# A fused four-layer cross-attention kernel as one straight chain: barriers and loop gone, setup reordered, other engine orders

## The chip, the cores and the metric

The kernel runs on one core of a Trainium2 chip. The metric is the device time of one execution in microseconds (us), as the median of several executions. PE is TensorE, DVE VectorE, ACT ScalarE, POOL GpSimd, and SP is SyncE, whose queue issues nearly all DMAs.

## The reference

32 independent batches, each with x of 100x128 and a context of 1444x128, go through four layers one after the other. Cut to what matters:

```python
# L0: memory token from the pooled context, rope, 16 heads of 64, masked softmax, feed-forward
pooled = rms_norm(ctx.mean(axis=1), w) @ to_mem_tokens_w        # the context enters only through its mean
x = x + softmax(mask(rope(q) @ rope(k).T)) @ v @ to_out_w;  x = x + silu(g) * a @ ff_w2 + ff_b2
# L1: 16 heads of 8, queries x, keys and values from the 1444 rows of the context
x = layernorm(x + softmax(q @ k.T / sqrt(8)) @ v @ Wo.T + bo)
# L2: self-attention on ln(x), cross-attention on the context (16 heads of 8), geglu feed-forward
x = attention(ln1(x), ln1(x)) + x;  x = attention(ln2(x), ctx) + x;  x = geglu(ln3(x)) + x
# L3: one head of 128 against the raw context
x = x + softmax(x @ ctx.T) @ ctx
```

## The kernel before, in words

**Pipeline over batches.** The work of one batch is cut into 14 streams (`LAGS`, L61): `local` (layer L0) for batch s in step s, the preparation and key maxima of the first long attention (`prep1`, `stacks1`, `maxima1`) for batch s-1, the attention itself with the self-attention behind it (`cross1`, `pv1`, `keys2`) for s-2, the second long attention (`queries2`, `stacks2`, `values2`, `maxima2`, `cross2`, `pv2`) for s-3, and `final` (its output, the feed-forward and L3) for s-4. One step of the pipeline (an iteration) so works on five batches. There are 36 iterations: four that fill (`fill0` to `fill3`), 28 full ones (`loop`), four that drain (`drain1` to `drain4`).

**Order within an iteration.** Each engine runs the streams' instructions merged into one sequence by `merged` (L1176): every step of a stream yields a tick, and `place` (L1172) turns the tick into a place by interpolation in the table `PLACES[kind][engine][stream]` (L124 to L1155). A place only decides which instruction stands ahead of which on its engine. An engine is never reordered at run time: what stands behind a waiting instruction waits too. On SP this holds for DMA issues.

**Long attentions.** Keys and queries are split into three bf16 parts (`qhi`, `qmid`, `qlo`, `khi`, ...), written to memory by SP (`park_queries` L1437, `park_keys` L1451, the tensors `q_parts` and `k_parts`) and read back stacked (`stack_queries` L1446, `stack_keys` L1458) into `q_stack` and `k_stack`. PE computes the row maxima's scores `rowmax` (L1635), which DVE reduces to `mx` (L2219), and the scores `unit` (L1675), which ACT exponentiates to `prob` (L2016); PE then multiplies by the values, `pv_acc` (L1692). Both attentions share `k_stack`, the buffers `qhi`, `qmid`, `qlo` and two banks of `rowmax` and of `unit`.

**Chains.** `chain` (near L2580) puts several iterations into one block. Inside a chain, engines run from one iteration into the next with semaphore waits alone. At its end the last iteration closes its streams (`closing`), all semaphores are cleared behind a barrier of all engines (`all_engine_barrier`, L2588), and the next chain starts. There are 9 chains: one for the four fills, seven passes through a hardware loop (`Fori`) of four full iterations each (`CHAIN`, L119), one for the four drains:

```python
chain(*[(f"fill{start}", ...) for start in range(PRE)])
with nc.Fori(0, (B - PRE) // CHAIN, hint_back_edge=True) as r:
    chain(*[("loop", {stream: r * CHAIN + (PRE + n - lag) ...}) for n in range(CHAIN)])
chain(*[(f"drain{end}", ...) for end in range(1, PRE + 1)])
```

**Setup.** A block of its own (L1308 to L1339) goes ahead of the first chain: SP issues 27 DMAs for all weights and constants and waits for the last, DVE clears `pv` and sets the ones rows of `k_stack`, POOL clears `kbd` and `q_stack` and sets `v_aug` to one. Only then does `fill0` load `x` (L1480) and the transposed context `ctxT` (L1481) of the first batch. In `local`, ACT sums `ctxT` (L2023) for the pooled mean; PE (L1598), DVE and POOL make the memory token of it; PE then projects with `w_qkv` (L1736).

## Time and profile before

| what | value |
|---|---|
| median of 3 runs | 3795.87 us (3789.72 to 3796.15) |
| the profiled execution | 3799.29 us |
| its span, first to last instruction | 3797.5 us |
| PE busy | 3450.6 us (91% of the span) |
| DVE busy | 3065.5 us (81%) |
| ACT busy | 2608.1 us (69%) |
| POOL busy | 1422.1 us (37%) |
| mean granted TensorE clock | 0.975 of 2.4 GHz |

The profile is one execution. Busy time is summed per engine; the time of a matmul is modelled at its end, so a PE that reads as busy may still have slack. The rows further down come from the whole page, from lists of waits (who waited, for whom), from timelines (instructions in order of time) and from tables of busy time in given stretches.

### The profile page before, as it was taken

The numbers are of one execution on the slowest core, as the hardware profiler recorded it, in microseconds if no ns is written. First come the engines' busy times: TensorE is split into PE (matmuls) and PEld (weight loads), VectorE is DVE, ScalarE is ACT, GpSimd is POOL, SyncE is SP. The second block draws the span as 40 slices with busy tenths as digits, with TensorE's granted clock in tenths as the row PEclk, the third lists the DMA queues.
The fourth block names the chain that finished last, engine by engine and source line by source line (L and its number), as shares of the span: only waits on it lengthen the run. The fifth ranks groups of instructions, "written<-read, shape, count | busy, mean of one in ns | idle before, by whom it ended". The sixth has DMA issues, their size and how long they took to land. (4 is left out here: it accounts for less than half of the span.)

```text
span 3797.5 us, 116816 instructions
## 1 busy us (share of the span) xinstructions
PE 3450.6 (91%) x44960; PEld 2427.1 (64%) x44960; DVE 3065.5 (81%) x6918; ACT 2608.1 (69%) x5697; POOL 1422.1 (37%) x2026
## 2 busy tenths in 40 slices
PE   3789999989999899989999899998999989998987
PEld 2456666666666666666666666666666666666654
DVE  2678888888888888878888788887888888887863
ACT  1456777767777777767777677776777777776663
POOL 2543443433444333344343344333344433334210
PEclk9989999999999999999999999999999999999997
DMA  2243334434334344433444433444433434343432
GB/s 81 63 98 109 85 98 119 113 106 111 103 88 111 108 113 108 114 85 99 119 113 109 109 103 79 119 109 106 112 103 92 107 108 113 105 121 89 101 93 45
DMA packets 229122, 386.27 MB, mean 102 GB/s; under 512 B 120294, under 2 KB 129240, under 8 KB 228428
## 3 DMA queue, kind: packets, MB, share of 16 engines
q1 hardware_dynamic: 228556, 378.63, 37.8%
q8 instruction: 367, 6.01, 0.7%
q14 instruction: 199, 1.63, 0.2%
HBM read 300.72 MB, written 77.53 MB: 100 GB/s over the span
## 5 line engine op out<-in xcount | busy, mean ns | idle before, releaser
L2016 ACT ACTIVATE prob<-unit 128x400 f32<-128x400 f32 x3072 | 1425.0, 504 | 598.7 <-PE unit L1675 578.2
L2219 DVE TENSOR_REDUCE mx<-rowmax 128x1 f32<-128x481 f32 (+3 forms) x2496 | 1544.5, 649 | 163.4 <-PE rowmax L1635 153.8
L1675 PE MATMUL unit<-q_stack,k_stack 128*128 128x200 bf16 x6144 | 916.2, 254 | 103.1 <-PEq L2588 53.9
L1635 PE MATMUL rowmax<-khi,q_rows 128*128 128x481 bf16 (+3 forms) x2496 | 861.2, 374 | 62.4 <-DVE mx L2219 42.1
L1675 PEld LDWEIGHTS unit<-q_stack,k_stack 128*128 128x128 bf16 x6144 | 511.9, 99 | 492.2 <-issue 222.0
L1692 PE MATMUL pv_acc<-prob,v_aug 128*9 128x100 f32 x24576 | 628.1, 250 | 5.6 <-issue 2.8
L1692 PEld LDWEIGHTS pv_acc<-prob,v_aug 128*9 128x9 f32 x24576 | 503.7, 91 | 109.3 <-issue 64.5
L1635 PEld LDWEIGHTS rowmax<-khi,q_rows 128*128 128x128 bf16 (+1 forms) x2496 | 244.9, 101 | 316.3 <-DVE mx L2219 253.6
L2488 POOL TENSOR_TENSOR kf<-kf,khi 128x481 f32<-128x481 f32 (+1 forms) x192 | 212.5, 1107 | 363.9 <-ACT kf L1974 357.1
L2032 ACT ACTIVATE rope_b<-bank_l 32x404 f32<-32x404 f32 x512 | 254.9, 498 | 30.9 <-PE bank_l L1736 18.9
L2514 POOL TENSOR_TENSOR wide<-rope_a,rope_b 128x100 f32<-128x100 f32 x256 | 101.5, 397 | 366.0 <-DVE rope_b L2323 353.7
L2492 POOL TENSOR_TENSOR klo<-kf,kmid 128x481 bf16<-128x481 f32 (+1 forms) x192 | 212.0, 1104 | 15.4
L2519 POOL TENSOR_TENSOR kbd<-rope_a,rope_b 64x101 f32<-64x101 f32 x512 | 202.7, 396 | 40.1
L2531 POOL TENSOR_TENSOR sm<-sm,stat_local 100x468 f32<-100x468 f32 x128 | 123.7, 966 | 149.0 <-DVE stat_local L2340 148.7
L2471 POOL TENSOR_TENSOR stat_queries<-stat_queries,minus_half 100x1 f32<-100x1 f32 x32 | 17.6, 549 | 386.9 <-DVE stat_queries L2163 386.9
L2525 POOL TENSOR_TENSOR sm<-sm,stat_local 100x468 f32<-100x468 f32 x128 | 123.7, 966 | 85.8 <-DVE stat_local L2328 81.8
L1736 PEld LDWEIGHTS bank_l<-xnT,w_qkv 128*128 128x128 f32 x1024 | 135.2, 197 | 30.2 <-issue 13.5
L2561 POOL TENSOR_TENSOR sm<-sm,stat_cross 100x400 f32<-100x400 f32 x128 | 107.2, 857 | 109.1 <-DVE stat_cross L2395 109.1
L1736 PE MATMUL bank_l<-xnT,w_qkv 128*128 128x101 f32 x1024 | 137.7, 279 | 9.9 <-DVE rope_a L2321 9.6
L2001 ACT ACTIVATE pv<-pv_acc 9x400 f32<-9x400 f32 x128 | 63.4, 495 | 115.7 <-PEq L2588 68.2
L1985 ACT ACTIVATE v_aug<-bank_s 128x512 f32<-128x512 f32 (+1 forms) x192 | 108.1, 563 | 45.6 <-PE bank_s L1611 44.8
L1750 PE MATMUL bank_l<-kbd,wide 128*100 128x234 f32 x512 | 126.4, 370 | 6.0 <-DVE sm L2337 4.8
(197 smaller groups left out, 5852.8 us busy)
## 6 DMA issues: line engine op xcount, KB each, us to landing
k_stack<-k_parts SPq DMA_DIRECT2D x1536, 90.2 KB, 3.3
ctxT<-in_ctxT SPq DMA_DIRECT2D x160, 722.0 KB, 5.3
k_parts<-khi SPq DMA_DIRECT2D x64, 361.0 KB, 2.7
k_parts<-kmid SPq DMA_DIRECT2D x64, 361.0 KB, 3.4
k_parts<-klo SPq DMA_DIRECT2D x64, 361.0 KB, 3.9
ctxN<-in_ctx_main SPq DMA_DIRECT2D x32, 704.0 KB
q_stack<-q_parts SPq DMA_DIRECT2D x768, 12.5 KB
q_stack<-mrow SPq DMA_DIRECT2D x128, 0.8 KB
```

The source lines that it names most:

```text
L1635: mm(rowmax[0:w, (n + L) % 2, 0:cw], flat[:, t * P:t * P + w], kpart[L, "hi"][:, at:at + cw], start=True, stop=True).then_inc(*up(f"max{L} ...
L1675: last = mm(unit[:, u % 2, i * 2 * T:(i + 1) * 2 * T], k_stack[:, p, at:at + P], qs[:, 2 * p * T:2 * (p + 1) * T], start=True, stop=True)
L1692: last = mm(pv_acc[32 * j:32 * j + VW, g * T:(g + 1) * T], v_aug[L][:, c, VW * h:VW * (h + 1)], prob[ring(L, u)][:, j * T:(j + 1) * T], st ...
L1736: last = mm(bank("qk", n)[:, (2 * i + j) * W:(2 * i + j + 1) * W], w_qkv[:, at + p * P:at + (p + 1) * P], xnT[:], start=True, stop=True)
L1750: last = mm(bank("score0", g)[0:T, i * 2 * KEYS0:(i + 1) * 2 * KEYS0], qT0[:, p, :], kbd0[:, p].rearrange("p j k -> p (j k)"), start=True, ...
L2016: nc.scalar.activation(prob[ring(L, u)][:], unit[:, u % 2, 0:GROUP * T], ACT.Exp, scale=scale).then_inc(*up(f"prob{L}", 1))
L2032: last = nc.scalar.activation(rope_b[into, n % 2], bank("qk", n)[out_of, 0:4 * W].rearrange("p (i w) -> p i w", i=2), ACT.Copy)
L2219: v.tensor_reduce(mx[L][0:w, t, s:s + 1], rowmax[0:w, (n + L) % 2, 0:K_CUTS[s][1]], AX.X, ALU.max).then_inc(*up(f"max{L}_read", 1))
L2488: g.tensor_tensor(f, f, hi, ALU.subtract).then_inc(*up(f"k{L}_r", 1))
L2492: g.tensor_tensor(lo, f, mid_, ALU.subtract).then_inc(*up(f"k{L}_lo", 1))
L2519: g.tensor_tensor(kbd0[q, p, j, 0:W], ra[q, W:2 * W], rb[q, W:2 * W], ALU.add).then_inc(*up("roped", 1))
L2525: g.tensor_tensor(d, d, by_head(sta[0:T, 32 + 4 * n:36 + 4 * n]), ALU.mult).then_inc(*up("prob0", 1))
```

## The change

It makes these edits:

1. The loop and the chains go. All 36 iterations form one chain, so one barrier is left, at the end. The kind of each iteration (`fill0`, ..., `loop`, ..., `drain4`) still selects its table. Addresses that depended on the loop's register are constants.
2. The setup block issues 9 DMAs: `x` of the first batch, six small constants, `ctxT` of the first batch, `w_qkv`. It waits only for the six. The other 17 loads and the two of `kbd` stand on SP's queue in `fill0`; PE waits for `w_qkv` ahead of its first projection and for the rest ahead of the first `score0`.
3. DVE sets the ones rows of `k_stack`, and POOL clears `q_stack` and sets `v_aug`, in `fill0` behind the softmax of `local` (tick 42). PE, ACT and SP wait for that before they first use these buffers.
4. `PLACES` is another table for `fill1` to `fill3`, `loop` and the drains.

```diff
-CHAIN = 4
@@ PLACES["loop"]["sync"] and ["tensor"], two streams of each
-            "prep1": ([0.2, 12, 50, 58], [3.262, 22.15, 54.296, 61.496]),
+            "prep1": ([0.2, 12, 50, 58], [6.844, 41.2, 50.2, 57.4]),
-            "cross1": ([14], [21.55]),
+            "cross1": ([14], [59.2]),
@@ setup
+        constants = [
+            (cols[:], a["cols"]), (ident[:], a["c_ident"]), (ones_mean[:], a["c_mean"]), (w_mem[:], a["w_mem"]),
+            (cos2[:], a["c_cos"]), (sin2[:], a["c_sin"]),
+        ]
             @block.sync
             def _(sp):
-                for dst, src in loads:
-                    sp.dma_start(dst, src).then_inc(loaded, 16)
...
-                sp.wait_ge(loaded, 16 * (len(loads) + 2))
+                sp.dma_start(x0[:], a["x"][0]).then_inc(sems["x0_in"], 16)
+                for dst, src in constants:
+                    sp.dma_start(dst, src).then_inc(early, 16)
+                sp.dma_start(ctxT["local"][:], a["ctxT"][0]).then_inc(sems["ctxT_local_in"], 16)
+                sp.dma_start(w_qkv[:], a["w_qkv"]).then_inc(qkv_loaded, 16)
+                sp.wait_ge(early, 16 * len(constants))
...
-                nc.vector.memset(k_stack[KROWS:P], 1.0)
...
-                for L in (1, 2):
-                    nc.gpsimd.memset(q_stack[L][:], 0.0)
-                    nc.gpsimd.memset(v_aug[L][:], 1.0).then_inc(ones_set, 1)
@@ local of SP, PE, DVE and POOL
+                    if first:
...
+                        for dst, src in loads:
+                            sp.dma_start(dst, src).then_inc(loaded, 16)
...
+                            if first:
+                                pe.wait_ge(qkv_loaded, 16)
...
+                        if first and g == 0:
+                            pe.wait_ge(loaded, 16 * (len(loads) + 2))
...
+                    if first:
+                        v.memset(k_stack[KROWS:P], 1.0).then_inc(key_ones_set, 1)
...
+                        for L in (1, 2):
+                            g.memset(q_stack[L][:], 0.0).then_inc(queries_cleared, 1)
+                            g.memset(v_aug[L][:], 1.0).then_inc(ones_set, 1)
@@ the end of xattn_program
-        chain(*[(f"fill{start}", {stream: start - lag for stream, lag in LAGS.items() if lag <= start}) for start in range(PRE)])
-        with nc.Fori(0, (B - PRE) // CHAIN, hint_back_edge=True) as r:
-            chain(*[("loop", {stream: r * CHAIN + (PRE + n - lag) for stream, lag in LAGS.items()}) for n in range(CHAIN)])
-        chain(*[(f"drain{end}", {stream: B - 1 + end - lag for stream, lag in LAGS.items() if lag >= end}) for end in range(1, PRE + 1)])
+        kinds = [f"fill{n}" for n in range(PRE)] + ["loop"] * (B - PRE) + [f"drain{n}" for n in range(1, PRE + 1)]
+        chain(*[(kind, live(step)) for step, kind in enumerate(kinds)])
```

**The order on SP at the start of a full iteration.** The first rows of an iteration in the queue of SP, before. Line 1487 is the context for `prep1`, 1480 and 1481 are `local`'s inputs, 1572 to 1574 the inputs of `final`, 1437 parks query parts, of the second attention first and of the first attention in the last rows; 1531 is the context for `cross1`:

```order
L1487 DMA ctxT<-in_ctxT 128x1444
L1480 ISA
L1480 DMA x<-in_x 100x128
L1481 ISA
L1481 DMA ctxT<-in_ctxT 128x1444
L1572 ISA
L1572 DMA ctxT<-in_ctxT 128x1444
...
L1437 DMA q_parts<-qlo 128x100
L1446 DMA q_stack<-q_parts 8x8x100 x12
L1458 DMA k_stack<-k_parts 16x2x1444 x6
L1531 ISA
L1531 DMA ctxT<-in_ctxT 128x1444
```

The same place now (1492 and 1493 are `local`'s inputs, 1438 the parking, 1499 the context for `prep1`, 1584 that of `final`, 1453 parks the keys of the first attention, 1543 is the context for `cross1`):

```order
L1492 DMA x<-in_x 100x128
L1493 DMA ctxT<-in_ctxT 128x1444
L1438 DMA q_parts<-qhi 128x100
L1438 DMA q_parts<-qmid 128x100
L1438 DMA q_parts<-qlo 128x100
L1499 DMA ctxT<-in_ctxT 128x1444
L1584 DMA ctxT<-in_ctxT 128x1444
L1585 DMA ctxN<-in_ctx_main 128x1408
...
L1453 DMA k_parts<-klo 128x1444
L1543 DMA ctxT<-in_ctxT 128x1444
```

The query parts of the second attention have moved ahead of three of the four large loads, and the context for `cross1` has moved from ahead of the first attention's parking to behind its keys.

**The order on DVE in fill0, and on SP in the setup.** DVE behind the softmax of `local`, now (2369 is the residual x1, which reads PE's `out0`):

```order
L2346 TENSOR_REDUCE stat_local<-sm 100x4
L2347 RECIPROCAL stat_local<-stat_local 100x4
L2366 MEMSET k_stack 32x11552
L2369 TENSOR_TENSOR x<-bank_l,x 100x128
```

The write of `k_stack` now stands between the last softmax sums and the residual; before it was the second instruction of the setup. And the head of SP's queue now:

```order
L1323 DMA x<-in_x 100x128
L1325 DMA cols<-in_cols 128x13
L1325 DMA ident<-in_c_ident 128x128
L1325 DMA ones_mean<-in_c_mean 128x128
L1325 DMA w_mem<-in_w_mem 128x128
L1325 DMA cos<-in_c_cos 128x202
L1325 DMA sin<-in_c_sin 128x202
L1326 DMA ctxT<-in_ctxT 128x1444
L1327 DMA w_qkv<-in_w_qkv 128x3072
```

`x` and `ctxT` of the first batch were 28th and 29th in the queue, behind the wait for all loads; now they are first and eighth.

## Rows read from the trace of the kernel before

**Rows 1.** The page: busy time of each engine, and granted clock and DMA in 40 slices

```profile
PE 3450.6 (91%) x44960; PEld 2427.1 (64%) x44960; DVE 3065.5 (81%) x6918; ACT 2608.1 (69%) x5697; POOL 1422.1 (37%) x2026
PEclk9989999999999999999999999999999999999997
```

**Rows 2.** Timeline of SP: the store of a batch's output in three iterations

```profile
686.36 0.32 SPq L1577 DMA_DIRECT2D out<-x  x1
796.95 0.33 SPq L1577 DMA_DIRECT2D out<-x  x1
914.88 0.33 SPq L1577 DMA_DIRECT2D out<-x  x1
```

**Rows 3.** The barrier's waits, over the whole span; then one place in PE's timeline

```profile
PE unit L1675 <- PEq L2588: 53.9, 8, 7.8
```

```profile
798.46 0.27 PE L1593 MATMUL bank_s<-ident,mxm 128*3 128x128 f32 x1 [0.25 <-DVE mxm L2230]
806.01 0.84 PE L1675 MATMUL unit<-q_stack,k_stack 128*128 128x200 bf16 x4 [7.27 <-PEq L2588]
```

**Rows 4.** Tables of stretches: busy time of each engine in three iterations inside a chain; then 20 us of one

```profile
core 0: us, PE busy (x) PEld busy (x) DVE busy (x) ACT busy (x) POOL busy (x), PEclk, DMA share, GB/s
467.00:577.50 110.50, 105.16 (x1410) 74.55 (x1409) 95.86 (x219) 81.60 (x180) 44.22 (x63) 1.00 0.41 108
577.50:687.70 110.20, 103.97 (x1399) 73.43 (x1398) 94.22 (x212) 80.84 (x177) 44.20 (x63) 1.00 0.41 107
687.70:798.30 110.60, 105.26 (x1411) 74.62 (x1409) 96.21 (x220) 81.23 (x178) 44.20 (x63) 1.00 0.42 108
...
577.50:587.50 10.00, 8.33 (x140) 5.30 (x138) 8.04 (x25) 7.90 (x19) 1.28 (x3) 1.00 0.75 248
587.50:597.50 10.00, 8.22 (x143) 5.18 (x136) 8.19 (x22) 5.94 (x13) 1.33 (x3) 1.00 0.53 185
```

**Rows 5.** Lists of waits, whole span: us in total, times, longest us

```profile
PE bank_c L1593 <- DVE xs_cross L2170: 29.2, 29, 1.2
PE bank_s L1593 <- DVE qf L2200: 12.9, 13, 2.4
DVE qf L2200 <- DMA q_parts<-qlo: 18.2, 17, 2.7
```

**Rows 6.** Start: timelines of SP, ACT, PE, the first 22.9 us, and two DMAs' sizes

```profile
0.74 0.41 SPq L1312 DMA_DIRECT2D ident<-in_c_ident  x1
1.21 0.42 SPq L1312 DMA_DIRECT2D ones_mean<-in_c_mean  x1
...
23.27 0.35 SPq L1481 DMA_DIRECT2D ctxT<-in_ctxT  x1
```

```profile
27.54 1.41 ACT L2023 ACTIVATE ctxT<-ctxT 128x1444 f32<-128x1444 f32 x1 [3.36 <-DMA ctxT<-in_ctxT]
```

```profile
32.28 2.00 PE L1736 MATMUL bank_l<-xnT,w_qkv 128*128 128x101 f32 x8 [0.34 <-DVE xnT L2315]
```

```profile
0.00:22.90 22.90, 0.00 (x0) 0.00 (x0) 10.43 (x6) 0.00 (x0) 7.59 (x10) 1.00 0.75 234
```

```profile
ctxT<-in_ctxT SPq DMA_DIRECT2D x160, 722.0 KB, 5.3
...
w_qkv<-in_w_qkv SPq DMA_DIRECT2D x1, 1536.0 KB
```

**Rows 7.** Timelines of DVE and POOL: the memsets of the setup, and DVE's gap in fill0

```profile
3.73 9.69 DVE L1324 MEMSET k_stack<- 32x11552 bf16 x1 [2.44 <-issue]
```

```profile
3.73 1.54 POOL L1339 MEMSET v_aug<- 128x1728 f32 x1
```

```profile
83.87 0.29 DVE L2348 TENSOR_TENSOR x<-bank_l,x 100x128 f32<-100x128 f32 x1 [13.25 <-PE bank_l L1776]
```

**Rows 8.** Timelines of SP and PE in a full iteration: cross1's context, its reader

```profile
711.30 0.36 SPq L1531 DMA_DIRECT2D ctxT<-in_ctxT  x1
...
747.14 0.46 SPq L1451 DMA_DIRECT2D k_parts<-klo  x1
```

```profile
762.41 1.00 PE L1604 MATMUL bank_s<-ctxT,wkv 128*128 128x482 f32 x2
```

More of the change, by code:

```diff
@@ L505 @@
[L505 to L509 removed]
[12 rows of a table removed]
[L522 to L555 removed]
+                [94.07]),
@@ L984 @@
                  108, 108.95, 109.9, 110.85],
[4 rows of a table removed]
[4 rows of a table added]
             "values2": (
                 [42, 43.55, 45.1],
[1 row of a table removed]
[1 row of a table added]
             "keys2": (
                 [98.7, 100.7, 102.7],
[1 row of a table removed]
[1 row of a table added]
+        },
+        "vector": {
+            "final": (
[32 rows of a table added]
+        },
+        "gpsimd": {
+            "queries2": (
+                [0.2],
+                [3.091]),
+            "final": (
+                [1.2],
+                [10.812]),
+            "prep1": (
+                [13, 47, 49, 51],
+                [12.738, 15.786, 18.691, 30.992]),
+            "cross1": (
+                [58, 61, 73, 74.8, 76.6, 78.4],
+                [52.901, 55.647, 75.139, 79.451, 81.297, 88.011]),
+            "keys2": (
+                [99.5, 101.5, 103.5],
+                [72.233, 82.209, 85.11]),
+        },
+    },
+    "drain2": {
+        "sync": {
+            "final": (
+                [0.3, 37],
+                [2.602, 80.974]),
+            "cross1": (
+                [14],
+                [4.402]),
+            "queries2": (
+                [5],
+                [5.257]),
+            "stacks2": (
+                [7, 12.5, 24, 30, 35.5, 47],
+                [9.145, 16.345, 19.945, 33.468, 34.068, 37.668]),
+            "maxima2": (
+                [22.55, 36.5, 50.45, 64.4],
+                [32.868, 42.491, 54.635, 61.944]),
+            "keys2": (
+                [105],
+                [72.965]),
+        },
+        "tensor": {
[14 rows of a table added]
+            "final": (
[32 rows of a table added]
+        },
+        "scalar": {
+            "final": (
[27 rows of a table added]
         },
@@ L1307, in xattn_program @@
         ]
+        for name in ("x0_in", "ctxT_local_in"):
+            sems[name] = ctx.enter_context(nc.semaphore(name))
         with nc.Block() as block:
@@ L1353, in iteration @@
             before = dict(ended)
+            first = list(batches) == ["local"]
             def sem(name):
@@ L1479, in local @@
                     was(sp, "keys2", "k2", 3)
-                    sp.dma_start(x0[:], a["x"][b]).then_inc(*up("x0_in", 16))
-                    sp.dma_start(ctxT["local"][:], a["ctxT"][b]).then_inc(*up("ctxT_local_in", 16))
+                    if first:
+                        up("ctxT_local_in", 16)
+                        up("x0_in", 16)
+                        for dst, src in loads:
+                            sp.dma_start(dst, src).then_inc(loaded, 16)
+                        for j in range(2):
+                            sp.dma_start(kbd0[64 * j:64 * j + 64, :, j, T + 1:KEYS0],
+                                         a["pm_k"][64 * j:64 * j + 64]).then_inc(loaded, 16)
+                    else:
+                        sp.dma_start(x0[:], a["x"][b]).then_inc(*up("x0_in", 16))
+                        sp.dma_start(ctxT["local"][:], a["ctxT"][b]).then_inc(*up("ctxT_local_in", 16))
                 def prep1():
@@ L2536, in local @@
                     normalised(3)
+                    if first:
+                        for L in (1, 2):
+                            g.memset(q_stack[L][:], 0.0).then_inc(queries_cleared, 1)
+                            g.memset(v_aug[L][:], 1.0).then_inc(ones_set, 1)
+                        pool_eng.wait_ge(ones_set, 2)
+                        for L in (1, 2):
+                            last_ones = v_aug[L][:, NC - 1, :].rearrange("p (h w) -> p h w", w=VW)[:, :, DH]
+                            g.tensor_copy(last_ones, col("tail_mask").to_broadcast([P, H])).then_inc(tails_set, 1)
                     yield 60
```

301 lines of the change are left out of this document (129 added, 172 removed), and 751 rows, old and new, of the table PLACES.

## The prediction

> **What bounds the kernel now.** I read the busy shares first: PE is busy for 91% of the span, DVE for 81%, ACT for 69% [rows 1]. PE is the engine to beat, but a share that is averaged over start, body and seams doesn't say where its other 9% go. So I cut the span into stages. The store of a batch's output comes once per iteration: from 686.36 to 796.95 are 110.6 us, from 796.95 to 914.88 are 117.9 us [rows 2]. The first interval lies inside a chain, the second holds the end of one. In the list of waits, PE waits for the barrier 8 times, 53.9 us in all; one of these holes is seen in its timeline, where PE has nothing from the transposition at 798.46 until the scores at 806.01, an idle time of 7.27 us, which is the whole of 117.9 - 110.6 [rows 3]. So nothing of a hole is won back later.
>
> Inside a chain PE is nearly full. Three iterations take 110.5, 110.2 and 110.6 us, with PE busy for 105.16, 103.97 and 105.26, DVE for some 95 and ACT for some 81; (331.3 - 314.4) / 3 leaves 5.6 us of idle PE in each [rows 4]. Over half of it is in the first 20 us of an iteration, where PE is busy for 8.33 and 8.22 of 10 us. There the list of waits has a cause that can be removed: DVE waits 17 times, 18.2 us in all, for the parking of `qlo` before it may overwrite `qf`'s parts, and PE behind it 13 times, 12.9 us. Another, PE's wait for `xs_cross`, comes 29 times with 29.2 us [rows 5].
>
> **The change, part by part.**
>
> *One chain.* It removes eight of nine barriers; the ninth ends the program in both. PE's waits for them are 53.9 us, and since the longer store interval showed that a hole counts in full, the term is **-54 us**. The bounds are narrow: seven seams at 7.3 and a shorter one, so 50 to 58, the upper end if the crowd of loads right behind a barrier costs something on top. Addresses that are constants take some register instructions off SP, on no path that I see: nothing.
>
> *The setup.* Before, 27 DMAs were issued and awaited; `ctxT` of the first batch went out at 23.27, its reader on ACT started at 27.54 and PE's first projection at 32.28 [rows 6]. Now it is the eighth issue. At 0.47 us an issue (0.74 to 1.21) it goes out near 0.74 + 7 x 0.47 = 4.0 us. Before, 27.54 - 23.27 = 4.3 us passed from issue to reader; about 450 KB are ahead of it now, for which I add 1 us. ACT starts near 9.3 instead of 27.54: **-18 us**. The new wait of PE for `w_qkv` comes at 32.28 - 18 = 14 us; up to it 450 + 722 + 1536 KB have to land, 2.7 MB, at the 234 GB/s of the old setup 11.6 us, so near 12.5 us. It is hidden by a small margin only. If it isn't, the gain is 14; if DMAs run faster with fewer in flight, it is 20. The 19 other loads follow on SP in `fill0`, some 9 us of issue, and PE asks for them only at `score0`, over 20 us after its first projection. Queued behind that wait are only `local`'s own steps. Nothing for them.
>
> *The moved memsets.* The one of `k_stack` takes 9.69 us on DVE. It now stands ahead of the residual in `fill0`, where DVE was idle for 13.25 us waiting for PE's `out0` [rows 7]. The cover is 3.6 us larger than the work, so it costs nothing; without that cover it would delay all that follows by up to 9.7 us once. POOL's four memsets (two of 1.54 us and two a little shorter) were done beside DVE's in the setup, the first from the same 3.73 on as DVE's [rows 7]: neither held the other up, and so I count them at nothing again. The Trainium skill, "SBUF — State Buffer", section "SBUF: two separate sides", says that VectorE in a two-port mode and GpSimd lock a shared pair of ports against each other for a whole instruction. By that rule 9.7 + 5.9 = 15.6 us would stand in the gap of 13.25, and the sum would be up to 2.4 us worse; the two memsets of the trace that overlap speak against it here.
>
> *The order of the 28 full iterations.* This is the term with the least support, and it is multiplied by 28. The queue of SP puts the second attention's query parts ahead of three large loads. The wait for them on PE is 12.9 / 28 = 0.5 us an iteration and should go. The `xs_cross` wait, 1.0 us an iteration, is a chain DVE, POOL, DVE, PE with about as much PE work ahead of it as before; I leave it. Of the remaining 5.6 - 0.5 - 1.0 = 4.1 us I take half: on PE `local`'s first projections and `final`'s feed-forward stand earlier, in the stretch that is poorest in work, which gives an in-order PE something to do while rows of maxima wait for DVE. So 0.5 + 2.0 = 2.5 us, **-70 us** in all, an interval of 108.1 us. The ends are all of the idle time, 5.6 us (-157), and, as no reason excludes a loss, one new wait as long as `xs_cross`'s, +1.0 us (+28).
>
> *The partial iterations.* They are eight, work is the same, and the new tables can save or cost about one such wait each: nothing, with 8 us to each side.
>
> The sum is 54 + 18 + 70 = 142 us. The profiled execution took 3799.3 us, which gives 3657; it stood 3.4 us above the median, so **3654 us**, 3.7% less. A measurement of this kernel tells about 0.2%, some 8 us, from no change.
>
> **The rivals.**
>
> *The order gives nothing* (interval 110.6). For it: DVE has 95 us of work in 110, so PE may only swap one wait for another; PE's idle time is spread over many waits of 0.3 us. Against it: the one clear stall is taken away. 3796 - 54 - 18 = 3724 us. Chance 0.17.
>
> *The order takes nearly all idle time*, 4.5 us an iteration. For it: PE reads as fully busy in parts of the iteration, and the seams of iterations are now all alike, so one table fits all of them. 3796 - 72 - 126 = 3598 us. Chance 0.18.
>
> *A load comes late in every iteration, and the kernel is slower.* The context for `cross1` was issued at 711.30; now it stands behind the first attention's key parking, whose last issue was at 747.14, ready to be read 5.3 us after its own issue, near 753. Its reader, the first key piece of the second attention, was on PE at 762.41 [rows 6, 8]. The slack falls from 46 us to some 9. If the keys are parked later than before and the reader comes earlier, PE stands still at that matmul with `unit` and `rowmax` behind it. The point from which this decides, with no gain from the order, is 72 / 28 = 2.6 us of wait an iteration, that is a shift of 12 us between the two; at 3.5 us the time is 3796 - 72 + 98 = 3822 us. Chance 0.03.
>
> *The single chain isn't what it says*: longer code could stall the fetch of instructions. Every iteration already begins with a branch to a block of its own, and inside a chain no hole is seen there. Chance 0.02, at an added 1 us an iteration 3682 us, inside the range.
>
> **How the numbers follow.** The forecast has 0.60, with 3625 to 3690 as its own range (50 to 58 for the seams, 14 to 20 for the start, 1.3 to 3.4 us an iteration for the order). The range reaches to both rivals beside it, 3595 to 3730, and leaves out the slower one and what goes below. Faster: 0.60 + 0.17 + 0.18 + 0.02 = 0.97; the slower rival keeps 0.03, of which I give a little to no change: 0.96, 0.01, 0.03.
>
> **What would show it.** In the new profile the waits for the barrier on PE should be gone but for the last, and all 27 intervals between stores in the full iterations alike, near 108. The granted clock should be 1.00 without a break through the body. ACT's sum of `ctxT` should start near 9 us, the first projection near 14 without a wait for `w_qkv`. DVE's memset should end before `out0`. The wait of `qf` for the parking of `qlo` should vanish from the list. The forecast is wrong if intervals stay at 110.6 (the order gave nothing), if they are over 113 with PE waiting for `ctxT`, or if PE's first projection comes after 18 us.

## The result, and the profile after

The changed kernel takes **3581.9 us** (median of 4, 3580.0 to 3584.1) against 3793.9 for the kernel before (one run more than in the table above): ratio 0.944, 95% interval 0.943 to 0.946. That is 212 us less; the forecast was 142 less, and 3582 lies below its range. The page of the profiled execution (span 3582.0 us), its rows of busy time and of the granted clock:

```profile
PE 3381.0 (94%) x44960; PEld 2436.5 (68%) x44960; DVE 3010.9 (84%) x6916; ACT 2620.7 (73%) x5697; POOL 1417.4 (40%) x2028
PEclk8889999999999999999999999999999999999997
```

PE issues as many matmuls as before, yet its busy time fell by 70 us [rows 1]. Three stretches of one iteration each, with the columns of rows 4:

```profile
422.30:528.10 105.80, 102.93 (x1408) 75.25 (x1407) 93.51 (x218) 81.78 (x179) 44.06 (x63) 1.00 0.43 111
528.10:633.00 104.90, 102.04 (x1400) 74.39 (x1399) 92.62 (x216) 80.87 (x177) 43.89 (x63) 1.00 0.46 113
1057.40:1162.70 105.30, 102.43 (x1402) 74.77 (x1401) 92.96 (x216) 81.23 (x178) 44.06 (x63) 1.00 0.42 110
```

An iteration lasts (105.8 + 104.9 + 105.3) / 3 = 105.3 us where 110.4 stood [rows 4]. PE is idle for 2.9 us of it and was for 5.6; the other 2.3 us came out of its *busy* time, 102.5 against 104.8. The 27 intervals between the stores of the full iterations lie between 104.2 and 107.1 us, 105.77 on average. In the kernel before they lay between 108.9 and 118.6, 112.34 on average: 117.8 for the six that hold a seam (the end of a chain with its barrier), 110.8 for the others.

The list of waits of PE, whole span:

```profile
PE unit L1688 <- ACT prob L2035: 46.2, 114, 1.4
PE bank_c L1605 <- DVE xs_queries L2189: 14.2, 29, 1.9
...
PE rowmax L1647 <- DVE mx L2238: 10.0, 29, 1.0
...
PE bank_s L1605 <- DVE junk_final L2289: 8.6, 29, 0.8
```

The waits for the barrier, for `xs_cross` and for `qf` [rows 3, 5] are gone; the one for `xs_queries` is new. The start, from the timelines of SP, ACT and PE [rows 6]:

```profile
3.98 0.43 SPq L1326 DMA_DIRECT2D ctxT<-in_ctxT  x1
4.45 0.43 SPq L1327 DMA_DIRECT2D w_qkv<-in_w_qkv  x1
```

```profile
8.12 1.41 ACT L2042 ACTIVATE ctxT<-ctxT 128x1444 f32<-128x1444 f32 x1 [0.90 <-DMA ctxT<-in_ctxT]
```

```profile
12.86 2.00 PE L1751 MATMUL bank_l<-xnT,w_qkv 128*128 128x101 f32 x8 [0.34 <-DVE xnT L2334]
```

ACT's sum starts 19.4 us earlier, PE's first projection too (32.28 to 12.86), and what it waits for last is DVE's `xnT`, not the weights. DVE around the moved write [rows 7]:

```profile
53.67 9.69 DVE L2366 MEMSET k_stack<- 32x11552 bf16 x1 [2.46 <-issue]
64.46 0.29 DVE L2369 TENSOR_TENSOR x<-bank_l,x 100x128 f32<-100x128 f32 x1 [1.10 <-PE bank_l L1793]
```

2.46 + 9.69 + 1.10 = 13.25 us is the old gap to the hundredth: the write is inside it.

### The profile page after: what moved, and what is told of

It is laid out like the page before. It is cut to its first block, busy times and chain, and to the rows that moved or that the text cites. A ratio compares the mean times of both kernels' runs of the same rounds, so it can differ in the third digit from the quotient of the medians.

```text
span 3582.0 us, 116410 instructions
## 1 busy us (share of the span) xinstructions
PE 3381.0 (94%) x44960; PEld 2436.5 (68%) x44960; DVE 3010.9 (84%) x6916; ACT 2620.7 (73%) x5697; POOL 1417.4 (40%) x2028
## 4 chain that ended last, share of the span: by engine, by line
PE 77%; DVE 13%; ACT 6%; issue 2%; POOL 1%; DMA 0%; SPq 0%; DVEq 0%; ACTq 0%; POOLq 0%
PE pv_acc L1705 13%; PE rowmax L1647 13%; PE unit L1688 12%; PE bank_s L1623 5%; DVE mx L2238 4%; PE bank_s L1616 4%; PE bank_l L1767 3%; PE bank_l L1751 3%; PE bank_c L1852 3%; PE bank_s L1955 2%; PE bank_s L1940 2%; ACT prob L2035 2%; ACT rope_b L2051 2%; PE bank_s L1922 2%; PE bank_l L1793 2%
## 5 line engine op out<-in xcount | busy, mean ns | idle before, releaser
L1688 PE MATMUL unit<-q_stack,k_stack 128*128 128x200 bf16 x6144 | 881.0, 250 | 58.9 <-ACT prob L2035 46.2
L1647 PE MATMUL rowmax<-khi,q_rows 128*128 128x481 bf16 (+3 forms) x2496 | 842.0, 373 | 14.9 <-DVE mx L2238 10.0
L1688 PEld LDWEIGHTS unit<-q_stack,k_stack 128*128 128x128 bf16 x6144 | 517.6, 98 | 363.6 <-ACT prob L2035 151.0
L2590 POOL TENSOR_TENSOR sm<-sm,stat_cross 100x400 f32<-100x400 f32 x128 | 107.2, 857 | 110.4 <-DVE stat_cross L2416 110.4
L2492 POOL TENSOR_TENSOR stat_local<-stat_local,minus_half 100x1 f32<-100x1 f32 x64 | 35.2, 550 | 217.5 <-DVE stat_local L2182 217.5
```

Of the source, the lines that this page charges most:

```text
L1647: mm(rowmax[0:w, (n + L) % 2, 0:cw], flat[:, t * P:t * P + w], kpart[L, "hi"][:, at:at + cw], start=True, stop=True).then_inc(*up(f"max{L} ...
L1688: last = mm(unit[:, u % 2, i * 2 * T:(i + 1) * 2 * T], k_stack[:, p, at:at + P], qs[:, 2 * p * T:2 * (p + 1) * T], start=True, stop=True)
```

## The experiments

Of a table, the diffs below show the entries around the edit, on one line each (first the ticks of a step, then its places). The tables of orders have the kinds `fill`, `loop` and `drain`. "The old loop table" is the one for full iterations, out of the kernel before, put into the changed kernel. In kernels with tables put together in this way, the tables take fewer lines, so a line of the changed kernel has a number lower by 712 in most of them (L1688 is L976) and one of the kernel before lower by 707. The interval is the mean between stores in the full iterations, in the profiled execution. Edits of a table touch the full iterations alone; edits of the program's steps (half_mx_new and half_mx_old, dup_new and dup_old, half_mended, and the added wait of old_pool_wait and old_mended) also act in the partial ones.

| kernel | median us | ratio to before, 95% | interval us |
|---|---|---|---|
| after | 3581.9 | 0.943 to 0.946 | 105.77 |
| old_tables | 3712.2 | 0.976 to 0.979 | 110.43 |
| old_loop | 3708.8 | 0.975 to 0.979 | 110.25 |
| before_newloop | 3645.4 | 0.959 to 0.962 | 107.18 |
| loop_sp_old | 3735.1 | 0.982 to 0.986 | 111.55 |
| sp_old_x_first | 3648.9 | 0.960 to 0.964 | 108.11 |
| old_park_first | 3697.1 | 0.973 to 0.977 | 109.77 |
| half_mx_new | 3572.6 | 0.940 to 0.944 | 105.78 |
| half_mx_old | 3677.8 | 0.967 to 0.973 | 109.52 |
| chain2 | 3839.0 | 1.010 to 1.015 | 114.08 |
| chain28 | 3737.8 | 0.983 to 0.986 | 110.49 |
| old_xs_late | 3727.2 | 0.981 to 0.985 | 110.76 |
| dup_new | 3636.6 | 0.957 to 0.961 | 107.54 |
| dup_old | 3749.8 | 0.986 to 0.991 | 111.34 |
| old_pool_wait | 3686.9 | 0.970 to 0.973 | 109.42 |
| old_mended | 3673.6 | 0.967 to 0.969 | 108.90 |
| new_qo_late | 3594.8 | 0.946 to 0.949 | 106.20 |
| half_mended | 3631.9 | 0.957 to 0.960 | 107.67 |
| new_pv_late | 3596.0 | 0.948 to 0.950 | 106.33 |

### Which part brings what

**old_tables**: the changed kernel, with every table as before.

```diff
-            "local": ([0], [0.415]),
+            "local": ([0], [3.862]),
...
```

> The changed kernel (one chain, new setup) with every table of PLACES as before. Theory A (the seams are worth 54 us, the start 19, the rest is the order of the full iterations): 3794 - 54 - 19 = 3721 us, interval between stores 110.7 us, ratio 0.981. Rival B (the chain itself made the iterations faster, since a loop and its registers are gone): interval near 106 us with the old tables too, so near 3590 us.

**old_loop**: the same for the kind `loop` alone, so the partial iterations keep their new tables.

```diff
-            "cross1": ([63, 65, 66.5], [72.284, 74.178, 76.643]),
+            "cross1": ([63, 65, 66.5], [77.341, 79.22, 83.072]),
...
```

> The changed kernel with the old table for the 28 full iterations alone; fills and drains keep the new ones. Theory A: 4 us below the run with all old tables, 3717 us, interval 110.7 us. Rival C (the tables of the partial iterations matter, through what they hand over to the body): more than 12 us below it.

**before_newloop**: the kernel before, chains and setup as they were, with the new table for full iterations.

```diff
-            "cross1": ([63, 65, 66.5], [77.341, 79.22, 83.072]),
+            "cross1": ([63, 65, 66.5], [72.284, 74.178, 76.643]),
...
```

> The kernel before, chains, loop and setup kept, with the new table for its full iterations alone. Theory A (the order works by itself): interval inside a chain 105.8 us, at a seam 113.0 us, 3794 - 28 x 4.9 = 3657 us, ratio 0.964. Rival D (the new order needs the unbroken chain): interval above 107.5 us, 3700 us or more.

One chain and the new setup are worth 3793.9 - 3712.2 = 82 us; the tables of the partial iterations 3712.2 - 3708.8 = 3 (under what can be told); the order of the full iterations 3708.8 - 3581.9 = **127 us**, 4.5 in each of 28. Putting a single stream or a single engine other than SP back to the old order of full iterations wasn't tried. The parts are not independent: in the kernel before, the new loop table alone brings 148 us, since its seams are cheaper with it. PE's waits for the barrier add up to 27.2 us there and to 53.9 with the old table, and an interval that holds a seam is 5.2 us longer than the others, and 7.1 with the old table.

Over all 27 intervals, from old_loop to the changed kernel, PE's idle time falls from 5.6 to 2.9 us an iteration and its busy time from 104.7 to 102.9: 2.7 and 1.8 us, the 4.5 of the order. To see in front of which steps the time went, I added up, for all of PE's instructions between the first and the 28th store, the time from the start of the one before to its own start. The most of it went in front of `rowmax` (16.04 to 13.92 us an iteration), `unit` (26.68 to 24.80), `xs_cross` (1.44 to 0.21) and `hT_final` (2.55 to 1.71). Some came back in front of `xs_queries` (0.10 to 0.67) and `junk_final` (0.09 to 0.53). This says where PE gains, not why.

**chain2, chain28**: the kernel before with 14 chains, and with one, in place of seven for its full iterations.

```diff
-CHAIN = 4
+CHAIN = 2
```

> The kernel before with a barrier after every second full iteration instead of every fourth (CHAIN = 2): seven barriers more, nothing else. Measured so far: start and eight seams together are 84 us (old_tables against before), of which the start is 19.4, so a seam would be 8.1. Theory G (the price of a seam is 8.1 to 8.4 us: 7.1 in the interval that holds it, the rest spread over the following iterations): 3794 + 7 x 8.3 = 3852 us, intervals alternately near 110.8 and 118. Rival H (a seam costs only the 7.3 us of its hole, and the rest of the 84 us is something else that the single chain brings): 3845 us. Rival I (the restarts get worse the more often they come, because the granted clock falls at each): over 3860.

> The kernel before with one chain for all 28 full iterations (CHAIN = 28): six barriers less, addresses still from registers. With 6.4 us a seam, as seven barriers more cost 45 us: 3794 - 38 = 3756 us, intervals all near 110.8. If a seam costs 8.1, as the 84 us of start and seams together would have it: 3745. If intervals come out at 110.4, as in the single chain with the old tables, the register-made addresses cost nothing and the rest was the iterations behind a seam; at 110.8 it is the addresses.

Seven seams more cost 45 us, 6.4 each; six less save 59 (3797.0 in the runs beside it), 9.9 each. Both came out below the times expected for them, and the two prices don't meet within their intervals (5.3 to 8.0 and 8.8 to 10.9). A part of this is the profile of the kernel before, which has its first store at 465.6 us where chain2 and chain28 have 460.2 and 459.4 with the same start; between the first and the 28th store a seam costs 6.7 and 8.4 us. Nor do the kernels differ in seams alone: a collision that is described below and costs 0.8 us shows in 23 of the 28 full iterations of the kernel before, in 16 of chain2 and in 28 of chain28. Why the prices differ isn't settled. Over both, 104 us for 13 seams give 8.0; old_tables gives another reading, 82 less the 19.4 of the start, 62 us for eight seams, 7.8 each.

What a seam costs beside its hole is seen in part. An interval that holds one is 7.1 us longer than the others, with 5.6 us more idle PE and 1.4 us more busy PE: of the 7.3 us of the hole a part is won back, and longer work comes on top. Stretches of the kernel before around the seam of rows 3, then the scores `unit` in the second and in the third of them:

```profile
798.00:806.00 8.00, 0.49 (x3) 0.09 (x2) 1.10 (x7) 0.22 (x1) 0.00 (x0) 0.81 0.39 144
806.00:810.00 4.00, 3.44 (x17) 2.26 (x17) 2.50 (x8) 3.20 (x9) 0.55 (x1) 0.52 0.77 239
810.00:814.00 4.00, 3.52 (x68) 2.58 (x68) 2.63 (x8) 3.04 (x9) 0.00 (x0) 1.00 0.98 398
```

```profile
L1675 PE MATMUL unit<-q_stack,k_stack 128*128 128x200 bf16 x12 | 2.6, 367 | 7.6 <-PEq L2588 7.3 <-ACT prob L2016 0.4
...
L1675 PE MATMUL unit<-q_stack,k_stack 128*128 128x200 bf16 x14 | 2.2, 253 | 0.7 <-ACT prob L2016 0.7
```

Behind a hole of 7.3 us the granted clock is 0.52, nearly all of the stretch on the lower level of 1.2 GHz, and the same matmul takes 0.37 us in place of 0.25. In the changed kernel the full iterations are at 1.00 throughout. The rest of a seam's price stands in the intervals without a seam: 110.8 us on average in the kernel before, 110.4 in old_tables, at a granted clock of 1.00 in nearly all of both. What makes them longer isn't shown.

### SP's queue

**loop_sp_old**: the changed kernel with the old order on SP alone. **sp_old_x_first**: the same, but `x` and `ctxT` of the next batch go first, as in the new table. **old_park_first**: the old loop table, with SP issuing these two and the parking of the second attention's query parts ahead of the other large loads.

```diff
-        "sync": {"local": ([0], [0.415]), "prep1": ([0.2, 12, 50, 58], [6.844, 41.2, 50.2, 57.4]),
-            "queries2": ([5], [5.044]), "final": ([0.3, 37], [7.444, 91.084]), "cross1": ([14], [59.2]),
+        "sync": {"local": ([0], [3.862]), "prep1": ([0.2, 12, 50, 58], [3.262, 22.15, 54.296, 61.496]),
+            "queries2": ([5], [6.862]), "final": ([0.3, 37], [5.062, 108.342]), "cross1": ([14], [21.55]),
```

From there to sp_old_x_first, and from old_loop to old_park_first:

```diff
-            "local": ([0], [3.862]),
+            "local": ([0], [0.415]),
```

```diff
-            "local": ([0], [3.862]), "prep1": ([0.2], [3.262]), "queries2": ([5], [6.862]), "final": ([0.3], [5.062]),
+            "local": ([0], [0.415]), "prep1": ([0.2], [6.844]), "queries2": ([5], [5.044]), "final": ([0.3], [7.444]),
```

> The changed kernel with the old order on SP alone in the full iterations; PE, ACT, DVE and POOL keep the new order. As the prediction had it (the parking of the query parts ahead of the large loads is worth 0.5 us an iteration, the rest is other engines' order): interval 106.3 us, 3596 us. Rival E (SP's queue is what made the difference): interval above 108 us, 3650 us or more.

> As the run with the old order on SP, but with the new place for the loads of x and of local's ctxT, so that these two stand first in each iteration. Theory F (the whole loss of that run is DVE's wait for x, 106.2 us, which came about because DVE now reads x at the head of an iteration): interval 106.3 us, about 3600 us. Rival E (the rest of SP's order matters as much): interval 108 us or more, over 3650 us.

> The changed kernel with the old full iterations, in which only SP's order is edited: x and local's ctxT first, then the parking of the second attention's query parts, then the loads for prep1 and final. The prediction's step: the wait of DVE's qf for the parking goes, 0.5 us an iteration, so 3709 - 14 = 3695 us, interval 109.8 us. Rival G (the wait was no cost, since PE catches up later): 3709 us, interval 110.3 us.

With SP's old order the new program is slower by 153 us than with its own: here the order of the queue is worth something only together with that of the engines it feeds. The list of waits of loop_sp_old:

```profile
PE bank_s L893 <- DVE junk_final L1577: 111.5, 30, 5.0
DVE junk_local L1466 <- DMA x<-in_x: 106.2, 28, 4.7
```

DVE now reads `x` at the head of an iteration, and SP's old order loads it behind a large `ctxT`. Putting it first gives back 86 of the 153 us; the wait for it falls to 34.0 us and the one behind it on PE to 40.3. The other 67 us were not taken apart. In the old order the parking alone is worth 3708.8 - 3697.1 = 12 us; the interval falls by the 0.5 us that the forecast had given it.

### Is it DVE's row maxima?

**half_mx_new, half_mx_old**: DVE takes its row maxima over half of the columns. This leaves half of the keys out of the maxima.

```diff
-                    v.tensor_reduce(mx[L][0:w, t, s:s + 1], rowmax[0:w, (n + L) % 2, 0:K_CUTS[s][1]], AX.X, ALU.max
+                    v.tensor_reduce(mx[L][0:w, t, s:s + 1], rowmax[0:w, (n + L) % 2, 0:K_CUTS[s][1] // 2], AX.X, ALU.max
```

> The changed kernel in which DVE's row maxima read half of each piece's columns; this leaves out half of the keys in the maxima, some 0.25 us in each of 78 maxima an iteration, 19 us of DVE work. Theory H (with the new order PE is all but full, and its idle time of 2.8 us is what can go): interval 103 us, PE's waits for mx gone. Rival I (the orders are bound by DVE and PE in turns): interval under 101 us.

> The same cut of DVE's work with the old table for the full iterations. Theory J (what the old order lost over the new one is PE waiting for DVE's maxima): the interval falls from 110.3 to within 1 us of that of the new order with the same cut. Rival K (it lost at chains of dependent steps, such as the norm ahead of xs_cross, the query parts and the start of an iteration): it stays 3 us or more above it.

The cut brings 9 us in the new order and 31 in the old one. In the new order none of it stands in the full iterations: their interval stays at 105.78 us, though DVE has 19 us less work in each, and neither expectation for half_mx_new had that. In the old order the interval falls by 0.7 us, and the rest of the 31 stands in the partial iterations. From start to start, `rowmax` falls from 16.04 to 13.26 us an iteration in half_mx_old. So the cut did away with these waits, and half of them came back in front of other steps: `hT_final` 2.55 to 3.12, `xs_final` 0.48 to 1.08, `x` 0.56 to 0.81. With the cut the two orders are still 3.7 of their 4.5 us apart: the pace of DVE's row maxima by itself is not what separates them.

### Is it PE's own work?

**dup_new, dup_old**: half of the query and key projections of the first layer are issued twice.

```diff
-                            for j, at in enumerate((0, E0)):
+                            for j, at in ((0, 0), (0, 0), (1, E0)):
```

> The kernel after with half of the query and key projections of the first layer (8 of 16 per batch) issued twice on PE into the same bank: 16 matmul passes more per iteration at 0.112 us of start-to-start time, 1.8 us, outputs unchanged. Theory P (the new order is bound by PE's own work): 3581.9 + some 31 x 1.8 = 3638 us, all of the added work seen. Rival Q (the new order is bound by other engines' chains, PE has slack that takes it up): below 3610.

> The same doubled projections with the old loop table. Theory P, old order bound partly by waits that doubled work can fill: the old loop table's 3708.8 rises by less than in the new order, 15 to 45 us (3724 to 3754). Rival R (old order is as PE-bound as the new, its extra time is PE work that takes longer per pass): rises by the same 56 us, to 3765.

In the new order all of the added work shows, 54.7 us, 1.77 an iteration of 1.8 added; in the old one 40.9 us, 1.09 an iteration. In its full iterations the new order is bound by PE; the old one has waits that can take up 40% of an added microsecond.

### The wait for xs_cross

**old_xs_late**: in the old loop table, PE transposes `xs_cross` 1.4 us later.

```diff
-            "cross1": ([63, 65, 66.5], [77.341, 79.22, 83.072]),
+            "cross1": ([63, 65, 66.5], [78.75, 80.62, 83.072]),
```

> The kernel after with the old loop table, in which two steps of PE stand later: the transposition of xs_cross by 1.4 us of plan and the projection that reads it by the same. In the run of the old loop table PE stood 1.44 us in front of this one transposition in every iteration, against 0.21 in the new order. Theory K (the old order loses at single steps where PE comes too early for a chain of other engines, each of which can be mended by itself): the start-to-start time in front of xs_cross falls from 1.44 to below 0.3, and 3708.8 falls by 28 x 1.2 = 34 us to 3675. Rival M (waits on PE are interchangeable: the time turns up as a longer wait in front of rowmax or unit, since DVE's row maxima set the pace in the old order): over 3698.

It was 18 us *slower* than old_loop. The wait in front of `xs_cross` did go (start to start 1.44 to 0.18 us), but `rowmax` rose from 16.04 to 17.59. PE's waits of the old loop table and, in the second block, of old_xs_late:

```profile
PE rowmax L935 <- DVE mx L1526: 42.9, 145, 1.0
PE bank_c L893 <- DVE xs_cross L1477: 33.3, 28, 1.2
```

```profile
PE rowmax L935 <- DVE mx L1526: 72.6, 199, 1.2
```

DVE is in order too, and PE now gives it later what it needs behind `xs_cross`: DVE's idle time rises from 0.40 to 0.59 us an iteration in front of `hT_cross` and from 1.15 to 1.56 in front of `wide`. That the row maxima behind these steps are late by this is my reading, not a test of its own. It suggests taking the wait from the engine that is late. What makes DVE late was in the timelines of the old loop table, DVE and POOL:

```profile
1177.85 0.35 DVE L1477 TENSOR_SCALAR xs_cross<-x,stat_cross 100x128 f32<-100x128 f32 x1
...
1180.25 1.21 DVE L1477 TENSOR_SCALAR xs_cross<-x,stat_cross 100x128 f32<-100x128 f32 x1
1181.86 0.38 DVE L1486 TENSOR_SCALAR hT_cross<-bank_c,cols 128x100 f32<-128x100 f32 x1 [0.40 <-PE bank_c L893]
```

```profile
1180.28 1.10 POOL L1797 TENSOR_TENSOR kf<-kf,khi 128x482 f32<-128x482 f32 x1
```

The same instruction on the same shape takes 0.35 us and, 2.4 us later, 1.21. The second runs beside a subtraction of POOL's and ends 0.08 us behind it, in all 28 full iterations.

**old_pool_wait**: the old loop table, and POOL starts that subtraction only when `xs_cross` is written. **old_mended** adds the parking of old_park_first.

```diff
                         other(pool_eng, "prep1", "k1_parked", 48)
+                        if "cross1" in batches:
+                            pool_eng.wait_ge(*normed_at("xs_ln1"))
```

> The kernel after with the old loop table and one wait more: POOL starts the subtraction of the second attention's first key piece only when DVE has written xs_cross. In the old order the two instructions start together in 28 iterations (DVE 1180.25, POOL 1180.28) and DVE's takes 1.21 us, to 1181.46, in place of 0.35, POOL's 1.10 to 1181.38; in the new order no such pair is seen and none of the 64 takes over 0.35. Theory S (DVE's instruction stands still while POOL's runs, and this is what PE waits for in front of xs_cross): the instruction takes 0.35, the start-to-start time in front of PE's transposition falls from 1.44 to near 0.55, and the time falls from 3708.8 by 28 x 0.87 = 24 us to 3685. Rival M (as in the run with the later transposition, the row maxima take the time back): instruction 0.35, time within 8 us of 3708.8. Rival T (POOL is not the cause): the instruction still takes 1.2.

> The old loop table with both mends: the parking of the second attention's query parts ahead of the large loads (measured alone: 3697.1) and POOL's wait for xs_cross. If the two causes are separate, 3697 - 24 = 3673 us; what is then left to the new order's 3581.9, some 90 us or 3.2 us an iteration, belongs to the arrangement as a whole. If one hides the other, within 8 us of the better one alone.

Both came out as the first theory had them, 3686.9 and 3673.6. An added wait made the kernel 22 us faster. The instruction's durations (ns, shortest, median, longest) in old_loop, and in old_pool_wait:

```profile
L1477 DVE TENSOR_SCALAR xs_cross<-x,stat_cross x64: 325/347/1212, 196.0 to 3566.2; 100x128 f32<-100x128 f32 x64
```

```profile
L1477 DVE TENSOR_SCALAR xs_cross<-x,stat_cross x64: 325/346/348, 193.9 to 3542.5; 100x128 f32<-100x128 f32 x64
```

The changed kernel has it at 325/338/347: its order keeps the two apart. Two other instructions of DVE show the same in groups over the whole span, of old_loop, and of the changed kernel:

```profile
L1630 DVE TENSOR_TENSOR rope_b<-rope_b,sin 128x404 f32<-128x404 f32 x128 | 81.2, 634 | 0.0
...
L1499 DVE TENSOR_TENSOR x<-junk_cross,x_kept 100x128 f32<-100x128 f32 x32 | 28.7, 895 | 1.1
```

```profile
L2342 DVE TENSOR_TENSOR rope_b<-rope_b,sin 128x404 f32<-128x404 f32 x128 | 74.3, 580 | 0.0
...
L2211 DVE TENSOR_TENSOR x<-junk_cross,x_kept 100x128 f32<-100x128 f32 x32 | 9.4, 292 | 1.1
```

Together DVE works 1.8 us less per iteration in the new order (104.78 to 102.94) for the same instructions. In the old order the addition to `x` starts 0.13 us behind a two-input instruction of POOL's that lasts 0.97 us; in the new one it starts 0.84 us behind the same. Only the first of the three, 0.87 us of it, was tried by itself.

### What is left, and the same place in the new order

**half_mended**: old_mended with the row maxima halved (half of the keys left out of them), to see whether the collision had masked DVE's pace.

> The old loop table with both mends and with DVE's row maxima taken over half of the columns (it leaves out half of the keys in the maxima, so it shows times only). Both mends alone: 3673.6 us; the cut alone took 31 us off the old loop table and 9 us off the new one. Theory D (after the mends DVE's maxima are what holds the old order back, and the collision had masked it): near 3595, interval near 106. Theory K2 (the rest is PE coming to chains of dependent steps too early at the start of an iteration, whatever DVE's maxima take): 3673.6 - 31 = 3643, within 10, interval near 108, PE still busy for only 0.8 to 0.9 of the first 15 us behind a store.

The cut brings 42 us here, 11 more than in the old order unmended, and the time stays 59 us above half_mx_new. Neither theory's number is met; it is nearer the second. In the full iterations old_mended is 3.1 us an iteration behind the new order, and with the cut on both sides 1.9. So a part of what is left does hang on DVE's maxima once the mends are in, and the larger part doesn't. From start to start PE still takes 0.80 us an iteration in front of `x` and 3.11 in front of `hT_final`, as in half_mx_old (0.81 and 3.12); in front of `xs_cross` it takes 0.57 for 1.44.

**new_qo_late**: the new tables, with PE's transpositions of `xs_queries` and of the second attention's output, and what follows them, 0.5 to 0.8 us later. **new_pv_late**: the new tables, with DVE's two copies `pv<-pv_acc` behind `xs_queries` in place of ahead of it.

```diff
-            "queries2": ([2, 3], [2.973, 3.678]),
+            "queries2": ([2, 3], [3.8, 4.5]),
...
-            "final": ([0.4, 0.8, 1.2, 3.5, 6], [3.035, 4.582, 6.744, 14.708, 15.64]),
+            "final": ([0.4, 0.8, 1.2, 3.5, 6], [3.035, 5.3, 7.2, 14.708, 15.64]),
```

```diff
-            "final": ([0.05, 0.1, 0.15], [1.642, 3.951, 7.524]),
+            "final": ([0.05, 0.1, 0.15], [2.8, 3.951, 7.524]),
```

> The kernel after (new tables) with four steps of PE later by 0.5 to 0.8 us of plan: the transpositions of xs_queries and of the second attention's output, in front of which PE loses 0.58 and 0.44 us an iteration, and the two projections behind them. Theory P alone (every microsecond of PE counts, doubled projections came through in full): up to 28 x 0.8 = 22 us less, 3560. Rival M (a later step on PE makes DVE, which is in order too, wait with the next instructions behind it, and PE gets the delay back in front of rowmax, as in the old order): 3580 to 3595.

> The kernel after with one pair of instructions of DVE later in every full iteration: its two copies of the second attention's output (pv<-pv_acc, 1.16 us, of which the scaling of xs_queries stands behind) come after xs_queries. In the last run but one, moving PE's side of this place later cost 13 us. Theory N (the wait of PE in front of xs_queries has to be mended on the engine that is late, not on the one that waits): xs_queries is written some 0.6 us earlier, limited by POOL's power for it, PE loses 0.2 instead of 0.58 there, and the time falls by 10 to 16 us to 3566 to 3572. Rival M (the copies are themselves waited for, by the transposition of pv, right behind): within 6 us of 3581.9, or slower.

Both are slower, by 13 and 14 us. In the first, PE's wait for `xs_queries` turned into one for `hT_queries` and a longer one for `prob`; in the second the copies are late for PE. PE's waits in the first, then in the second:

```profile
PE unit L976 <- ACT prob L1323: 58.5, 112, 1.4
PE bank_c L898 <- DVE hT_queries L1486: 12.2, 30, 0.9
```

```profile
PE bank_s L1016 <- DVE pv L1569: 22.6, 29, 1.3
```

My expectation for new_pv_late was wrong: I saw the copy that `xs_queries` waited behind, and not that `pv`'s transposition is PE's next step but one. No kernel here that does all of the work beats the changed one.

## Why the prediction missed

| term | forecast | measured |
|---|---|---|
| start | 18 | 19.4 |
| eight seams | 54 | 51 to 79 by chain2 and chain28, 62 by old_tables |
| order of the full iterations | 70 | 127 |
| partial iterations | 0 | 3 |
| sum | 142 | 212 |

*The step that failed* is the order's: "Of the remaining 5.6 - 0.5 - 1.0 = 4.1 us I take half", 2.5 us an iteration in all; it was 4.5. Three things in it were wrong.

The `xs_cross` wait was left in place as "a chain DVE, POOL, DVE, PE with about as much PE work ahead of it as before". Of the 1.23 us that PE lost there over the new order, 0.87 were not the chain but an instruction at 3.5 times its length. The trace of the kernel before had it in 23 of its 28 full iterations, in the timelines of DVE and POOL:

```profile
763.11 0.35 DVE L2170 TENSOR_SCALAR xs_cross<-x,stat_cross 100x128 f32<-100x128 f32 x1
...
765.51 1.21 DVE L2170 TENSOR_SCALAR xs_cross<-x,stat_cross 100x128 f32<-100x128 f32 x1
```

```profile
765.54 1.10 POOL L2488 TENSOR_TENSOR kf<-kf,khi 128x482 f32<-128x482 f32 x1
```

The list of waits names only the instruction that ended the wait. old_pool_wait prices this at 22 us, 0.8 an iteration where it happens in all 28.

The upper end, "all of the idle time, 5.6 us", was no ceiling by its own logic. The order took 2.7 us of idle PE and 1.8 us of *busy* PE (old_loop to the changed kernel, all 27 intervals). A matmul that starts behind a wait too short to be drawn as idle still starts late; from start to start `unit` fell from 26.68 to 24.80 us an iteration with the same 192 matmuls. The rival that took nearly all idle time (4.5 us, 3598) had the size right by this false route.

And half was a choice, not a reading. What the runs put in its place: 0.8 us an iteration for the first collision, 0.5 for the parking (they add: old_mended), and 3.1 that belong to the arrangement as a whole. The cause of these 3.1 stays open. The tests show what they are not: not the row maxima's pace alone (half_mended: 1.9 of them stand without it) and not PE's work alone (dup_old). The other two collisions, 0.9 us of DVE's time, are a candidate that was not tried. That PE reached dependent steps at the head of an iteration too early fits the longer times of the old order in front of `x` (0.56 us an iteration for 0.20) and `hT_final` (2.55 for 1.71), and wasn't tested either.

*The seams*: the removed waits were 53.9 us as read. But "nothing of a hole is won back later" was read from one pair of intervals whose difference happened to be the hole. On average 5.6 us of idle time stay, 1.4 us of busy PE come on top, which fits the lower clock behind the hole, and intervals without a seam were longer too, by a cause that isn't shown. Together this is about 8 us a seam in place of 7. The bounds, 50 to 58, were too narrow for it.

*The start* was right in kind and sum: ACT's sum at 8.1 for 9.3, the projection at 12.9 for 14, `w_qkv` hidden. *The forecast's own range*, 3625 to 3690, is a little narrower than its three pairs of bounds give when added (3623 to 3696); the measured time lies outside both. *The moved write of `k_stack`* cost nothing, as forecast, and ran beside three of POOL's memsets with both engines at the old durations (9.69; 1.43 and 1.54 us). The Trainium skill's rule on the pair of ports that VectorE and GpSimd share ("SBUF — State Buffer", section "SBUF: two separate sides") was rejected for this place, and the trace agrees with the rejection: none of these memsets, which read nothing, was slowed. The 15.6 us that the prediction worked out by the rule took them for instructions in a two-port mode, which no run shows. But in the full iterations the rule does hold: there an instruction of DVE with SBUF on both sides took 1.21 us beside POOL's 1.10, and 0.35 once kept apart. The page says the pair is held for a whole instruction by whichever starts first, and counts a VectorE instruction with two inputs in SBUF in where GpSimd reads SBUF too; DVE's start is logged 0.03 us ahead of POOL's, and yet DVE's is the longer one, so a logged start doesn't tell who got the pair. The kernel before shows both outcomes, in the timelines of DVE and of POOL:

```profile
883.08 1.28 DVE L2170 TENSOR_SCALAR xs_cross<-x,stat_cross 100x128 f32<-100x128 f32 x1
...
1333.59 0.35 DVE L2170 TENSOR_SCALAR xs_cross<-x,stat_cross 100x128 f32<-100x128 f32 x1
```

```profile
883.18 1.10 POOL L2488 TENSOR_TENSOR kf<-kf,khi 128x482 f32<-128x482 f32 x1
...
1333.70 1.21 POOL L2488 TENSOR_TENSOR kf<-kf,khi 128x482 f32<-128x482 f32 x1
```

With POOL's start logged about 0.1 us behind, DVE's takes 1.28 us the one time, and the other time DVE's keeps its 0.35 and POOL's takes 1.21 in place of 1.10. The second happens in 5 of the 28 full iterations: one of the two pays, never both, which fits a pair that one holds at a time. I weighed the rule where it could cost 2.4 us once and not where it cost 0.9 us 23 times.

*The rivals*: the late context for `cross1` did not come about. It is issued at 706.99 and its reader is at 726.35; the slack shrank to 19 us, less some 5 to 6 of landing. Longer code stalled nothing.

## What to carry to other kernels

Before costing a wait, compare the durations of one instruction with one shape over the trace: here a minimum of 325 and a maximum of 1212 ns was a collision, and an added wait on the other engine was the cure. Idle time of the bounding engine is no ceiling on what an order can give, since late starts hide in busy time; add up start-to-start times instead. In a program of in-order queues, moving one side of a dependence may only move the wait (three tries here, each 13 to 18 us slower), and a table for one queue is good or bad together with the others' tables.

## What was not expected of the hardware

In the changed kernel with the old loop table, a SBUF-to-SBUF instruction of VectorE of 0.35 us took 1.21 us when a two-input instruction of GpSimd, 1.10 us long, ran at the same time, in 28 of 28 full iterations; a wait that keeps them apart brings it back to 0.35 in all. In the kernel before it was so in 23 of 28, and in the other 5 it was GpSimd's that got longer, 1.10 to 1.21 us. A two-input addition of VectorE takes 0.98 us where it starts 0.13 us behind a two-input instruction of GpSimd, 0.97 us long, and 0.29 where it starts 0.84 us behind it. Two memsets, on the two engines at once, did not slow each other. Behind a hole of 7.3 us the granted clock of TensorE was 0.52 over the next 4 us, and one matmul took 0.37 us there for 0.25 at 1.00.
